# Full-height operands for the first layer's attention products

## The chip, the cores and the metric

The kernel runs on one core of a Trainium2 chip. The metric is the device time of one execution in microseconds (us), from the first to the last instruction with the little that lies around them. Of the core's engines, TensorE (PE in the profile, PEld for its weight loads) multiplies, VectorE (DVE) and ScalarE (ACT) work on its results, GpSimd (POOL) does some elementwise work and the indirect transfers, and SyncE (SP) issues most of the other transfers.

## The reference, cut to what matters

Two layers, each of cross attention and a mixture of experts, over x (4 batches of 512 tokens, 128 wide) with a context of 77 keys. There are 16 heads of 8.

```python
def layer(x, l):
    h = layernorm(x)
    q, k, v = heads(h @ Wq.T), heads(ctx @ Wk.T), heads(ctx @ Wv.T)   # 16 heads of 8
    s = q @ k.T / sqrt(8)
    if l == 0:
        p = softmax(s)
    else:
        s = where(mask == 0, -inf, s - slope[h] * (qpos - kpos))      # mask is all ones
        p = exp(s - max(s)) / (1 + sum(exp(s - max(s))))
    x = x + tanh(gx[l]) * ((p @ v) @ Wo.T + bo)                       # bo in layer 0 only
    h = layernorm(x)
    top2, idx = top_k(softmax(h @ router), 2)                         # 8 experts
    return x + tanh(gf[l]) * sum_k top2[k] * expert[idx[k]](h)        # 128 -> 512 -> gelu -> 128
```

## The kernel before

**Tiles.** The 16 heads lie in four groups of four (g). `qaug` holds the queries transposed, a batch and a group at a time: rows 0 to 31 and 32 to 63 hold the high part of the four heads' queries, rows 64 to 95 the low part, and in layer 1 rows 96 to 127 hold the position terms. `kaug` holds the keys in the same rows, 308 columns (4 heads by 77 keys) for each layer, group and batch, the columns spread so that a head's column has entries in that head's rows only. Both are of the type fp32r. In layer 0 the rows 96 to 127 of both were not used.

**Attention.** The 2048 tokens are taken in 8 units u of 256 tokens (two to a batch). For a unit TensorE does:
- `scores` (L882 in the profile): queries as weights, keys as moving columns, 8 products of 308 columns in four quarters, from which VectorE takes the maxima (L1216). In layer 1 each is followed by a mask product of the same 308 columns in bf16 (L885).
- `turn_maxima` (L900): turns the maxima, as a high and a low part, into rows 96 to 127, from where ScalarE copies them into `NM` (L654).
- `flipped` (L921, L923), 12 times two: the scores again with keys in the rows, `kaug` as weights of 103 columns and `qaug` as 256 moving columns (L921), and on top of it the product of the selectors `sel` with `NM` (L923), which takes off each head's maximum. ScalarE exponentiates each filled bank (L662). The selectors have the entries for the maxima in rows 96 to 127, and entries for the mask in rows 0 to 76, and `NM` rows 0 to 95 hold the mask terms in layer 1; as the mask is all ones, these are zeros there.
- `values` (L940), 48 products of 32 columns by 256, `out_product` (L1007, and in layer 0 a product of one row for the bias, L1009), `place`, `base` and `xn_turn` for the router and the next batch's queries.

The order is written out by hand: the scores of unit u+1 stand between the flipped products of unit u. All engines run their own list and wait on semaphores.

**Around it.** The rows of a later batch's queries are spread into `qaug` by 12 transfers of SyncE for each batch (`spread_q`, L372); in layer 0 another 32 of SyncE bring the position terms of the keys into `kaug` (L460), and ScalarE prepares the layer-1 keys in units 0 to 3 (L289, L647). GpSimd clears buffers at the start (L509 to L513), normalises batches 1 to 3 (L273) and copies the selectors (L559), on which the first `flipped` waits. After the attention comes the expert stage with 39 slots (L1093 to L1112), then the combination, then the second layer in the same form.

In layer 0 `scores` and the first product of `flipped` use 96 rows, the second product of `flipped` rows 96 to 127 alone; in layer 1 all use 128.

Of the kernel before, what the change touches and what calls it, by code (L numbers as in the profile page):

```python
# [34 lines left out]
B, Q, KV, D, H, HD = 4, 512, 77, 128, 16, 8  # L35
E, F, TOPK = 8, 512, 2
P = 128
# [98 lines left out]
def build(nc, x, ctxT, attnw, wo, bo, gates, posq, posk, mask, maskT, router, w1b, w2, consts, selects, out):  # L136
    ctx = ExitStack()
    with ctx:
# [5 lines left out]
        def sem(name):  # L144
            if name not in made:
                made[name] = ctx.enter_context(nc.semaphore(name))
            return made[name]
# [102 lines left out]
        def bank(n):  # L250
            return PS[:, 512 * n:512 * n + 512]
# [243 lines left out]
        @block.gpsimd  # L495
        def _(pool):
            chain = [0]

            def link(ins):

                chain[0] += 1
                ins.then_inc(sem("pool_chain"), 1)
                pool.wait_ge(sem("pool_chain"), chain[0])

            def apart(name, count):

                pool.wait_ge(sem(name), count)

            pool.memset(zeros[:, :], 0.0).then_inc(sem("zero_ready"), 1)  # L509
            pool.memset(vbd[:, :, :, :, :], 0.0).then_inc(sem("vbd_zero"), 1)  # L510
            pool.memset(onesb[:, :], 1.0).then_inc(sem("ones_ready"), 1)
            pool.memset(one[:, :], 1.0).then_inc(sem("one_ready"), 1)
            pool.memset(kaug[:, :, :, GK:KW].bitcast(F32), 0.0).then_inc(sem("kpad_ready"), 1)  # L513
            pool.wait_ge(sem("cst_in"), 16)
            pool.tensor_copy(identb[:, :], ident).then_inc(sem("identb_ready"), 1)
            pool.tensor_copy(trib[:, :], cst[:, C_TRI:C_TRI + P]).then_inc(sem("trib_ready"), 1)
            pool.tensor_copy(XR[:, :, :, D:ROW].rearrange("p t k o -> p (t k o)"), cst[:, C_TK:C_TK + PAIRS])\
                .then_inc(sem("ids_ready"), 1)

            guesses = [0]  # L520

            def finish_norm(t0, n, signal):

                guesses[0] += 1
                pool.wait_ge(sem("guess_ready"), guesses[0])
                normalise(pool, link, t0, n, signal)

            def finish_xm(l, u):

                pool.wait_ge(sem("seed_ready"), UNITS * l + u + 1)  # L530
                t0, n = 2 * u, 2
                newton(pool, link, t0, n, 1)
                link(pool.tensor_tensor(rstd[:, 2, t0:t0 + n], mv[:, t0:t0 + n, 0], rstd[:, 0, t0:t0 + n], ALU.mult))
                pool.tensor_scalar(rstd[:, 2, t0:t0 + n], rstd[:, 2, t0:t0 + n], -1.0, None, ALU.mult)\
                    .then_inc(sem(f"scale_ready{l}"), 1)
                apart(f"scale_ready{l}", u + 1)

            def scatter_rows(l, u):

                pool.wait_ge(sem("dest_ready"), UNITS * l + u + 1)  # L540
                for t in (2 * u, 2 * u + 1):
                    pool.wait_ge(sem("xr_ready"), NT * l + t + 1)
                    for k in range(TOPK):
                        pool.indirect_dma_start(xd, bass.IndirectOffsetOnAxis(ap=dest[:, t, k:k + 1], axis=0),  # L544
                                                XR[:, t, k, :], None).then_inc(sem(f"xd_in{l}"), 16)

            def dispatch(l):

                for u in range(UNITS):
                    if u < UNITS - 1:  # L550
                        finish_xm(l, u)
                    scatter_rows(l, u)

            pool.wait_ge(sem("norm_own"), 1)
            finish_norm(TPB, NT - TPB, "xn_pool")
            apart("xn_pool", B - 1)

            pool.wait_ge(sem("sel_in"), 16)
            pool.tensor_copy(sel[:, :, :].rearrange("p g c -> p (g c)"), selin).then_inc(sem("sel_ready"), 1)  # L559
            pool.wait_ge(sem("kpos_in"), 16)  # L560
            link(pool.tensor_copy(kpf, kpi))
            link(pool.tensor_scalar(kpf, kpf, cst[0:H, C_SL:C_SL + 1], None, ALU.mult))
            link(pool.tensor_copy(kph, kpf))
            pool.tensor_tensor(kpl, kpf, kph.bitcast(F32), ALU.subtract).then_inc(sem("kbias_ready"), 1)
            apart("kbias_ready", 1)

            for l in range(LAYERS):
                if l:

                    pool.wait_ge(sem("xd_in0"), 16 * PAIRS)  # L570
                    finish_norm(TPB, TPB, "xn_pool")
                    apart("xn_pool", B)
                    finish_norm(2 * TPB, NT - 2 * TPB, "xn_pool")
                    apart("xn_pool", 2 * (B - 1))

                dispatch(l)

                for s in range(SLOTS):
                    pool.wait_ge(sem("sid_ready"), SLOTS * l + s + 1)
                    pool.wait_ge(sem("y_ready"), SLOTS * l + s + 1)  # L580
                    pool.indirect_dma_start(yd[l], bass.IndirectOffsetOnAxis(ap=sidx[:, s:s + 1], axis=0),  # L581
                                            Yb[:, s % 4, :], None, bounds_check=TOPK * B * Q - 1,
                                            oob_is_err=False).then_inc(sem(f"scat{s % 4}"), 16)
# [218 lines left out]
        def _(pe):  # L802
# [52 lines left out]
            def scores(l, u, quarter):  # L855

                b, n = u // 2, 4 * u + quarter
                if n == 0:
                    if l == 0:
                        pe.wait_ge(sem("kaug_ready"), 1)  # L860
                        pe.wait_ge(sem("kaug_a"), 2)
                    else:
                        pe.wait_ge(sem("kaug_ready1"), JH)
                        pe.wait_ge(sem("kbias_in"), 16 * 2 * H)
                        pe.wait_ge(sem("maskb_ready"), 2)
                        pe.wait_ge(sem("identb_ready"), 1)
                if l and n == 4:
                    pe.wait_ge(sem("qlo_ready1"), 2)
                if n % 8 == 0:
                    if b:  # L870
                        pe.wait_ge(sem(f"qa_in{l}"), 16 * 3 * G * b)
                    else:
                        pe.wait_ge(sem(f"qlo_ready{l}"), 1)
                    if l:
                        pe.wait_ge(sem(f"pos_in{b}"), 16)
                K = P if l else 96
                t, hf = n // 2, n % 2
                if n >= 2:
                    pe.wait_ge(sem("max"), 4 * UNITS * l + n - 1)
                for g in (2 * hf, 2 * hf + 1):  # L880
                    at = P * (t % TPB)
                    last = pe.matmul(bank(g)[:, 0:GK], qaug[0:K, b % 2, g, at:at + P],  # L882
                                     kaug[0:K, l, B * g + b, 0:GK], start=True, stop=(l == 0))
                    if l:
                        last = pe.matmul(bank(g)[:, 0:GK].rearrange("p (j k) -> p j k", j=JH), identb[:, :],  # L885
                                         maskb[:, t, :].unsqueeze(1).to_broadcast([P, JH, KV]),
                                         start=False, stop=True)
                last.then_inc(sem("s_ps"), 1)
# [16 lines left out]
            def flipped(l, u, k):  # L905

                b, f = u // 2, FILLS * u + 1 + k
                c = k // 2
                if f >= 2:
                    pe.wait_ge(sem("ring"), FILLS * UNITS * l + f - 1)  # L910
                if k == 0:
                    pe.wait_ge(sem("ring"), FILLS * UNITS * l + FILLS * u + 1)
                    if u == 0:
                        pe.wait_ge(sem("sel_ready"), 1)
                        pe.wait_ge(sem("kpad_ready"), 1)
                K, low = (P, 0) if l else (96, 96)
                at = W2Q * (u % 2)
                for i in range(2):
                    g = 2 * (k % 2) + i
                    to = bank(4 + f % 2)[0:CH, W2Q * i:W2Q * i + W2Q]  # L920
                    pe.matmul(to, kaug[0:K, l, B * g + b, CH * c:CH * c + CH], qaug[0:K, b % 2, g, at:at + W2Q],  # L921
                              start=True, stop=False)
                    last = pe.matmul(to, sel[low:P, g, CH * c:CH * c + CH], NM[low:P, W2Q * u:W2Q * u + W2Q],  # L923
                                     start=False, stop=True)
                last.then_inc(sem("t_ps"), 1)

# [639 lines left out]
```

## Time and profile before

| | |
|---|---|
| median of 3 runs | 598.23 us (597.93 to 601.44) |
| profiled execution, device time | 595.26 us |
| its span | 593.3 us |
| mean granted TensorE clock | 0.757 of full speed |
| PE busy | 465.7 us (78%) |
| DVE, ACT, POOL busy | 305.6, 186.9, 194.9 us |

The span starts with the first instruction. The attention of layer 0 takes from about 39 to 225 us, its experts up to 340, the attention of layer 1 from about 367 to 466, its experts up to 577. The granted clock is given as a share of 2.4 GHz: 0.50 is the lower level, 1.2 GHz, and 1.00 the upper, 2.4 GHz.

### The profile page before, as it was taken

The numbers are of one execution on the slowest core, as the hardware profiler recorded it, in microseconds if no ns is written. First come the engines' busy times: TensorE is split into PE (matmuls) and PEld (weight loads), VectorE is DVE, ScalarE is ACT, GpSimd is POOL, SyncE is SP. The second block draws the span as 40 slices with busy tenths as digits, with TensorE's granted clock in tenths as the row PEclk, the third lists the DMA queues.
The fourth block names the chain that finished last, engine by engine and source line by source line (L and its number), as shares of the span: only waits on it lengthen the run. The fifth ranks groups of instructions, "written<-read, shape, count | busy, mean of one in ns | idle before, by whom it ended". The sixth has DMA issues, their size and how long they took to land.

```text
span 593.3 us, 10549 instructions
## 1 busy us (share of the span) xinstructions
PE 465.7 (78%) x3114; PEld 343.6 (58%) x3114; DVE 305.6 (52%) x1056; ACT 186.9 (31%) x347; POOL 194.9 (33%) x303
## 2 busy tenths in 40 slices
PE   4649999999999993189999717888999409999970
PEld 3325555555555552189898705666666308899870
DVE  4612232433433315256788556656668545666654
ACT  3513232433212132125422232324435312232223
POOL 2370000303303216233555503144334641444450
PEclk9856555557555555598999957989999857999995
DMA  8601102002030001476767381103120155776737
GB/s 196 118 6 30 25 0 55 18 0 73 21 143 19 9 10 45 152 207 201 214 190 230 117 280 39 45 10 90 31 80 23 33 157 144 219 207 213 229 95 213
DMA packets 61352, 62.06 MB, mean 105 GB/s; under 512 B 19740, under 2 KB 45490, under 8 KB 60882
## 3 DMA queue, kind: packets, MB, share of 16 engines
q1 hardware_dynamic: 53136, 51.06, 30.6%
q0 software_dynamic: 4544, 8.44, 4.2%
q10 hardware_dynamic: 3618, 1.91, 1.6%
q8 instruction: 27, 0.44, 0.3%
q14 instruction: 27, 0.22, 0.1%
HBM read 44.97 MB, written 12.23 MB: 96 GB/s over the span
## 4 chain that ended last, share of the span: by engine, by line
PE 56%; SPq 16%; DMA 8%; issue 8%; DVE 7%; ACT 2%; POOL 1%; POOLq 0%; DVEq 0%; ACTq 0%
PE PS L940 11%; PE PS L923 9%; PE PS L921 8%; SPq L409 6%; PE PS L1102 6%; PE PS L882 5%; PE PS L1112 4%; PE PS L1007 3%; DMA arenaA<-in_w1b 3%; SPq L417 3%; SPq L424 3%; DMA X<-in_x 3%; PE PS L1009 2%; PE PS L900 2%; PE PS L969 2%
## 5 line engine op out<-in xcount | busy, mean ns | idle before, releaser
L581 POOL DMA_INDIRECT yd<-arenaB,sidx x78 | 80.0, 1025 | 113.7 <-DVE arenaB L1469 101.2
L544 POOL DMA_INDIRECT xd<-XR,dest x64 | 63.1, 986 | 142.0 <-ACT XR L683 126.8
L1216 DVE TENSOR_REDUCE mx<-PS 128x8 f32<-128x616 f32 x64 | 50.6, 798 | 111.5 <-PE PS L882 83.3
L1102 PE MATMUL PS<-arenaB,arenaA 128*128 128x128 f32 x624 | 88.4, 287 | 10.5 <-DMA arenaA<-in_w1b 7.7
L777 ACT ACTIVATE arenaB<-arenaB 128x512 f32<-128x512 f32 x78 | 49.0, 630 | 130.7 <-DVE arenaB L1454 130.0
L1102 PEld LDWEIGHTS PS<-arenaB,arenaA 128*128 128x128 f32 x624 | 80.0, 201 | 14.8 <-DVE arenaB L1447 8.5
L1112 PE MATMUL PS<-W,arenaB 128*128 x624 | 84.7, 280 | 0.5 <-issue 0.4
L921 PE MATMUL PS<-qaug,kaug 96*103 96x256 f32 (+1 forms) x192 | 76.5, 410 | 8.7 <-issue 6.9
L1454 DVE TENSOR_TENSOR arenaB<-PS,arenaA 128x512 f32<-128x512 f32 x78 | 53.9, 691 | 47.5 <-PE PS L1102 47.1
L1112 PEld LDWEIGHTS PS<-W,arenaB 128*128 128x128 f32 x624 | 76.5, 193 | 1.5 <-issue 1.2
L923 PE MATMUL PS<-NM,sel 32*103 32x256 f32 (+1 forms) x192 | 74.4, 399 | 0.0
L882 PE MATMUL PS<-kaug,qaug 96*128 96x308 f32 (+1 forms) x128 | 49.7, 471 | 14.5 <-DVE qaug L1200 5.0
L662 ACT ACTIVATE arenaB<-PS 103x512 f32<-103x512 f32 x48 | 28.4, 596 | 89.0 <-PE PS L923 89.0
L921 PEld LDWEIGHTS PS<-qaug,kaug 96*103 96x103 f32 (+1 forms) x192 | 41.1, 214 | 23.3 <-issue 18.4
L923 PEld LDWEIGHTS PS<-NM,sel 32*103 32x103 f32 (+1 forms) x192 | 39.3, 205 | 23.0 <-issue 21.2
L662 ACT ACTIVATE arenaA<-PS 103x512 f32<-103x512 f32 x48 | 28.6, 596 | 72.1 <-PE PS L923 71.8
L1093 PE MATMUL PS<-cst,arenaA 128*128 128x128 f32 x78 | 22.3, 290 | 36.8 <-DMA arenaA<-xd 36.7
L882 PEld LDWEIGHTS PS<-kaug,qaug 96*128 96x128 f32 (+1 forms) x128 | 29.4, 258 | 22.5 <-issue 9.7
L261 POOL TENSOR_TENSOR misc<-misc 128x2 f32<-128x2 f32 (+3 forms) x23 | 4.6, 201 | 114.2 <-ACT misc L672 61.4
L1230 DVE RECIPROCAL arenaB<-PS 128x256 f32<-128x256 f32 x16 | 28.0, 1751 | 13.4 <-PE PS L940 13.4
L1093 PEld LDWEIGHTS PS<-cst,arenaA 128*128 128x128 f32 x78 | 11.6, 150 | 37.3 <-issue 36.8
L1447 DVE COPY arenaB<-PS 128x128 f32<-128x128 f32 x78 | 21.9, 281 | 18.1 <-PE PS L1093 17.4
(165 smaller groups left out, 627.3 us busy)
## 6 DMA issues: line engine op xcount, KB each, us to landing
arenaA<-in_w1b SPq DMA_DIRECT2D x78, 322.0 KB, 3.5
arenaA<-xd SPq DMA_DIRECT2D x78, 64.5 KB, 3.3
qaug<-arenaA SPq DMA_DIRECT2D x72, 64.0 KB, 2.0
W<-in_w SPq DMA_DIRECT2D x2, 2048.0 KB, 9.0
arenaA<-yd SPq DMA_DIRECT2D x16, 256.0 KB, 4.8
yd<-arenaB,sidx POOLq DMA_INDIRECT x78
xd<-zeros SPq DMA_DIRECT2D x16, 64.5 KB, 2.3
X<-in_x SPq DMA_DIRECT2D x4, 256.0 KB, 9.4
```

The lines of the kernel that those rows point to most:

```text
L544: pool.indirect_dma_start(xd, bass.IndirectOffsetOnAxis(ap=dest[:, t, k:k + 1], axis=0), XR[:, t, k, :], None).then_inc(sem(f"xd_in{l}"), 16)
L581: pool.indirect_dma_start(yd[l], bass.IndirectOffsetOnAxis(ap=sidx[:, s:s + 1], axis=0), Yb[:, s % 4, :], None, bounds_check=TOPK * B * Q - 1,
L662: act.activation(PTs[u % 2][:, 2 * k:2 * k + 2, :], bank(4 + (FILLS * u + 1 + k) % 2)[0:CH, 0:2 * W2Q].rearrange("p (m q) -> p m q", m=2), ...
L777: act.activation(ge[:, s % 4, :], hb[:, s % 2, :], ACT.Gelu_apprx_tanh)\
L882: last = pe.matmul(bank(g)[:, 0:GK], qaug[0:K, b % 2, g, at:at + P], kaug[0:K, l, B * g + b, 0:GK], start=True, stop=(l == 0))
L921: pe.matmul(to, kaug[0:K, l, B * g + b, CH * c:CH * c + CH], qaug[0:K, b % 2, g, at:at + W2Q], start=True, stop=False)
L923: last = pe.matmul(to, sel[low:P, g, CH * c:CH * c + CH], NM[low:P, W2Q * u:W2Q * u + W2Q], start=False, stop=True)
L940: last = pe.matmul(bank(6)[32 * g:32 * g + 32, W2Q * den:W2Q * den + W2Q], lhs, PTs[u % 2][:, G * c + g, :], start=(c == 0 and den == 0), ...
L1102: last = pe.matmul(bank(2 + s % 2)[:, P * n:P * n + P], WS[:, s % WRING, P * n:P * n + P], XT[:, s % 2, :], start=True, stop=True)
L1112: last = pe.matmul(bank(6 + s % 2)[:, 0:D], ge[:, s % 4, P * n:P * n + P], W2[:, bass.ds(at[s] + n * D, D)], start=(n == 0), stop=(n == FC ...
L1216: dve.tensor_reduce(m, s, AX.X, ALU.max).then_inc(sem("max"), 1)
L1454: dve.tensor_tensor(hb[:, s % 2, :].rearrange("p (n q) -> p n q", n=FC), bank(2 + s % 2).rearrange("p (n q) -> p n q", n=FC), WS[:, s % WR ...
```

## The change

In layer 0 the two score products and the selector product are issued over all 128 rows, as in layer 1. So that the added rows bring nothing into the sums, GpSimd clears them once at the start: rows 96 to 127 of `kaug`'s layer-0 columns (4928 elements in each of 32 rows), rows 96 to 127 of `qaug` (4096 elements each) and rows 0 to 95 of `NM` (2048 elements each). Each clearing waits for the one before it, the copies that follow on GpSimd wait for the last, and so does the first score product on TensorE. No product is added or dropped, and their columns stay as they were.

```diff
             pool.memset(kaug[:, :, :, GK:KW].bitcast(F32), 0.0).then_inc(sem("kpad_ready"), 1)
+            pool.wait_ge(sem("kpad_ready"), 1)
+            pool.memset(kaug[96:128, 0, :, 0:GK].bitcast(F32), 0.0).then_inc(sem("rows_zero"), 1)
+            pool.wait_ge(sem("rows_zero"), 1)
+            pool.memset(qaug[96:128, :, :, :].bitcast(F32), 0.0).then_inc(sem("rows_zero"), 1)
+            pool.wait_ge(sem("rows_zero"), 2)
+            pool.memset(NM[0:96, :].bitcast(F32), 0.0).then_inc(sem("rows_zero"), 1)
+            pool.wait_ge(sem("rows_zero"), 3)
             pool.wait_ge(sem("cst_in"), 16)
...
                         pe.wait_ge(sem("kaug_ready"), 1)
                         pe.wait_ge(sem("kaug_a"), 2)
+                        pe.wait_ge(sem("rows_zero"), 3)
...
-                K = P if l else 96
...
-                    last = pe.matmul(bank(g)[:, 0:GK], qaug[0:K, b % 2, g, at:at + P],
-                                     kaug[0:K, l, B * g + b, 0:GK], start=True, stop=(l == 0))
+                    last = pe.matmul(bank(g)[:, 0:GK], qaug[:, b % 2, g, at:at + P],
+                                     kaug[:, l, B * g + b, 0:GK], start=True, stop=(l == 0))
...
-                K, low = (P, 0) if l else (96, 96)
...
-                    pe.matmul(to, kaug[0:K, l, B * g + b, CH * c:CH * c + CH], qaug[0:K, b % 2, g, at:at + W2Q],
+                    pe.matmul(to, kaug[:, l, B * g + b, CH * c:CH * c + CH], qaug[:, b % 2, g, at:at + W2Q],
                               start=True, stop=False)
-                    last = pe.matmul(to, sel[low:P, g, CH * c:CH * c + CH], NM[low:P, W2Q * u:W2Q * u + W2Q],
+                    last = pe.matmul(to, sel[:, g, CH * c:CH * c + CH], NM[:, W2Q * u:W2Q * u + W2Q],
                                      start=False, stop=True)
```

The only list that gains rows is GpSimd's, at its start. Before (-) and after (+), with the line numbers of each kernel:

```order
 L512 MEMSET one 1x128
 L513 MEMSET kaug 128x32x2
-L515 CAST identb<-cst 128x128 [waits cst_in]
-L516 CAST trib<-cst 128x128
-L517 COPY XR<-cst 128x32
+L515 MEMSET kaug 32x16x308 [waits kpad_ready]
+L517 MEMSET qaug 32x4096 [waits rows_zero]
+L519 MEMSET NM 96x2048 [waits rows_zero]
+L522 CAST identb<-cst 128x128 [waits cst_in,rows_zero]
+L523 CAST trib<-cst 128x128
+L524 COPY XR<-cst 128x32
```

Three clearings stand ahead of the three copies; the next instruction on GpSimd, the first of the normalisation, waits for VectorE as before.

## Rows read from the trace of the kernel before

**Rows 1.** The page: the granted clock in 40 slices of the span.

```profile
PEclk9856555557555555598999957989999857999995
```

**Rows 2.** Stretches of both attentions: us, busy of each engine, PEclk, DMA, GB/s.

```profile
39.00:224.70 185.70, 183.37 (x817) 103.24 (x817) 57.85 (x189) 54.46 (x110) 30.98 (x62) 0.55 0.11 32
63.00:84.00 21.00, 21.00 (x88) 11.55 (x88) 7.55 (x23) 5.90 (x10) 0.00 (x0) 0.50 0.00 1
368.80:465.80 97.00, 86.78 (x836) 63.89 (x836) 60.04 (x209) 41.48 (x86) 35.91 (x76) 0.94 0.17 45
...
399.00:409.80 10.80, 10.80 (x113) 8.04 (x111) 6.82 (x27) 5.61 (x12) 2.33 (x7) 1.00 0.31 74
409.80:425.60 15.80, 12.45 (x110) 8.84 (x110) 9.83 (x29) 5.72 (x12) 6.05 (x11) 0.89 0.14 38
```

**Rows 3.** TensorE in order of time, layer 0: start, us, instruction.

```profile
63.08 0.53 PE L923 MATMUL PS<-NM,sel 32*103 32x256 f32 x1
63.54 0.54 PE L921 MATMUL PS<-qaug,kaug 96*103 96x256 f32 x1
...
66.36 0.88 PE L882 MATMUL PS<-kaug,qaug 96*128 96x308 f32 x2
...
67.38 0.54 PE L923 MATMUL PS<-NM,sel 32*103 32x256 f32 x1
...
73.08 0.82 PE L1007 MATMUL PS<-wox,arenaB 128*128 128x136 f32 x2
73.83 0.81 PE L1009 MATMUL PS<-box,one 1*128 1x136 f32 x2
...
88.68 0.36 PE L921 MATMUL PS<-qaug,kaug 96*103 96x256 f32 x1
88.97 0.36 PE L923 MATMUL PS<-NM,sel 32*103 32x256 f32 x1
```

**Rows 4.** A weight load of TensorE in layer 0, with the idle time before it.

```profile
64.01 0.24 PEld L923 LDWEIGHTS PS<-NM,sel 32*103 32x103 f32 x1 [0.22 <-issue]
```

**Rows 5.** TensorE in order of time, layer 1.

```profile
369.18 0.41 PE L923 MATMUL PS<-NM,sel 128*103 128x256 f32 x1
369.39 0.41 PE L921 MATMUL PS<-qaug,kaug 128*103 128x256 f32 x1
...
392.03 0.73 PE L1007 MATMUL PS<-wox,arenaB 128*128 128x136 f32 x4
392.51 0.39 PE L882 MATMUL PS<-kaug,qaug 128*128 128x308 f32 x1
...
404.34 0.39 PE L882 MATMUL PS<-kaug,qaug 128*128 128x308 f32 x1
...
404.90 0.39 PE L921 MATMUL PS<-qaug,kaug 128*103 128x256 f32 x1
```

**Rows 6.** GpSimd in order of time, the start.

```profile
0.86 2.66 POOL L510 MEMSET vbd<- 103x3072 f32 x1
...
23.60 0.20 POOL L261 TENSOR_TENSOR misc<-misc 128x12 f32<-128x12 f32 x1 [17.48 <-DVE misc L1172]
...
37.70 1.21 POOL L559 CAST sel<-arenaB 128x1236 fp32r<-128x1236 f32 x1
```

**Rows 7.** TensorE in order of time, the first score products.

```profile
25.91 1.37 PE L882 MATMUL PS<-kaug,qaug 96*128 96x308 f32 x4 [4.04 <-DVE qaug L1200]
```

**Rows 8.** ScalarE in order of time, the end of unit 0 of layer 0.

```profile
57.08 1.32 ACT L289 ACTIVATE kaug<-W,cst 96x1232 fp32r<-96x1232 f32 x1
58.42 1.50 ACT L647 ACTIVATE kaug<-cst 32x308 fp32r<-32x308 f32 x4
```

**Rows 9.** SyncE's own transfers in order of time, layer 0.

```profile
146.82 20.06 SPq L460 DMA_DIRECT2D kaug<-scratch  x32
```

**Rows 10.** TensorE where each expert stage begins.

```profile
250.05 0.66 PE L1093 MATMUL PS<-cst,arenaA 128*128 128x128 f32 x2 [17.37 <-DMA arenaA<-xd]
...
490.84 0.87 PE L1093 MATMUL PS<-cst,arenaA 128*128 128x128 f32 x2 [19.29 <-DMA arenaA<-xd]
```

## The prediction

> **What bounds the kernel now.** I read the row of the granted clock on the page first [rows 1]. It stands at 5 or 6 tenths in all but one of the slices that the first attention fills (the fourth to the fifteenth, of 14.8 us each) and at 9 and above over most of the second. The two attentions run the same code over the same number of tokens, so the next view is the table of stretches that sets them side by side [rows 2]. The first takes 185.7 us with TensorE busy 183.4 of them at a mean clock of 0.55. The second takes 97.0 us with TensorE busy 86.8 at 0.94. VectorE, ScalarE and GpSimd have 57.9, 54.5 and 31.0 us of work in those 185.7 us. So TensorE sets the end in layer 0, and almost nothing else does. The stretch from 63 to 84 us is the striking one: TensorE has no gap at all in 21 us, and the clock stays at the lower level, 1.2 GHz. The second attention at 399 to 409.8 us is just as free of gaps and has 2.4 GHz.
>
> The third view is TensorE in order of time, where I compare the starts of neighbours, since the ends are modelled. In layer 0, at the lower clock, a selector product of rows 96 to 127 and the following score product of rows 0 to 95 start 0.46 to 0.47 us apart (63.08 and 63.54) [rows 3]. The same two in layer 1, with all 128 rows and also at the lower clock, start 0.21 us apart (369.18 and 369.39) [rows 5]. 256 columns at 1.2 GHz are 0.213 us, so layer 1 streams without a hole and layer 0 pays 0.253 us more for each. The weight loads say what the 0.25 us is: a load in layer 0 takes 0.24 us and its unit idles 0.22 us before it, as long as the product before streams [rows 4]. Load and product take turns. They don't where neighbours use the same rows: from 66.36 to 67.38 us lie two products of 308 columns and one of 256, all on rows 0 to 95, in 1.02 us, against 0.73 us of streaming, so only about one such hole for three products [rows 3]. The hole belongs to the change of rows.
>
> **The change part by part.** All instructions of TensorE stay in number, order and columns. Two things change for them, and both are visible in layer 1.
>
> (1) The holes. There are 96 selector products in layer 0 and each has a change of rows ahead of it and one behind it: 192 holes. At the lower clock they are 192 x 0.253 = 48.6 us.
>
> (2) The clock. With the holes gone the products follow each other over the whole array, as in layer 1. There the clock is at the lower level at 369 us and at the upper one throughout 399 to 409.8 us [rows 2]. The added rows hold zeros, so zeros might not count as activity. Against that, in layer 1 rows 0 to 95 of `NM` are zeros too, and the mask products move zeros only. I take the clock of layer 1.
>
> I don't add (1) and (2), but take the attention of layer 1 as the pattern, since it has all waits at that pace, and correct it by what differs:
> - Pattern: 97.0 us, from the first flipped product to the last product of values [rows 2].
> - Without the mask products: four products, two of them masks, lie between 404.34 and 404.90 us [rows 5], 0.14 us each. 56 masks x 0.14 = -7.8 us.
> - With the bias products of one row (L1009): they stand between products of 128 rows and keep their changes of rows. At the lower clock two L1007 or two L1009 take 0.75 us (73.08 to 73.83) [rows 3], so eight take 3.0 us. The warm pitch of a pair with a hole is 0.29 us (88.68 to 88.97) against 0.467, so eight take about 3.0 x 0.62 = 1.9 us, where layer 1 has four in 0.48 us (392.03 to 392.51) [rows 5]. +1.4 for each of seven units, +9.8 us. Between +3.4 us (no hole, 4 x 0.12 us more a unit) and +17.6 (the cold pitch, 2.5 a unit).
> - Layer 1 has transfers of positions behind the queries; they hold back the scores of units 4 and 6. Unit 3 takes 15.8 us against 10.8 of the unit before it, the stall and the clock lost by it [rows 2]. In layer 0 there are none: -5.0 us; between 0, if the queries' own transfers are just as late, and -6.
> - ScalarE in units 0 to 3 of layer 0 also prepares the layer-1 keys, 1.32 + 1.50 = 2.8 us, between the last exponential and the copy of the maxima on which the next flipped products wait [rows 8]. TensorE has only the products of values and some small ones there, about 2 us at the upper clock. I take 1 us of waiting for each of four units, +4 us, between 0 and 4 x 2.8 = 11.
> - The router products of unit 0 and their waits on two copies: +1 us, between 0 and 2.
>
> 97.0 - 7.8 + 9.8 - 5.0 + 4 + 1 = 99.0 us in place of 185.7: 86.7 us less.
>
> (3) The clearings. GpSimd clears 3072 elements a row in 2.66 us [rows 6], 0.87 ns each. 4928 + 4096 + 2048 = 11072 elements are 9.6 us, from about 3.9 us (behind that one and three small ones) to 13.5 us. The row shows one pass over all rows at once, so I take the time by elements in a row; if the tiles of 32 rows went twice as slowly, the end would be 21.4 us. What hides it: GpSimd has nothing to do until 23.60 us, when VectorE releases it (an idle time of 17.5 us) [rows 6], and the score products, which now wait for the last clearing, start at 25.9 us [rows 7]. The three copies behind the clearings are used by nobody so early. The first flipped product waits for the selector copy (37.70 + 1.21 us), at the end of GpSimd's normalisation, which keeps its place. Cost 0. A part of VectorE's work for the first queries lies beside the clearings and may be slowed by them, and VectorE is what the score products wait for (4.04 us) [rows 7]; I bound that at a fifth of the clearings, 0 to 2 us, and take 0, as batches 1 to 3 arrive after them. If the cover were gone, each us of clearing would be a us of the end.
>
> (4) What is late next. SyncE issues the keys' positions (32 transfers, 20 us) [rows 9] behind the queries of batch 3, and the first expert weights behind these. The last batch's queries are made and spread in units 4 and 5 of 8, some 66 us into the pattern; 20 us more and the weights' landing stay inside 99 us and the 25 us of routing behind it. That tail is bound by GpSimd's scatters and transfers, and is the same at either clock: 224.7 to 250.05 us in layer 0, 465.8 to 490.84 us in layer 1 [rows 2, 10]. Experts and layer 1 don't change.
>
> The profiled execution took 595.26 us (span 593.3), the median is 598.23; 595.3 - 86.7 = 508.6, and against the median 598.2 - 86.7 = 511.5. I say 511.
>
> **Rules weighed against this.** The rows above say that a change of rows keeps the load from running under the product. The Trainium skill, "TensorE: Matmul & The Clock Gate", Part 3 (The mechanism), says the reverse, that a weight load overlaps running products only when its row group differs; by that rule the selector loads are the ones hidden now, and the change would hide nothing more. Layer 1's pitch of 0.21 us at full height contradicts it, and the trace decides. The same page (LDWEIGHTS) says that a load's time depends on its columns and not on its rows, and in its Part 1 that a busy engine is granted the full clock; by both together the change gives nothing, and 21 us without a gap at the lower clock [rows 2] speak against the second.
>
> **The rivals.**
> (A) The holes go, the clock stays. Zeros in a quarter or three quarters of the rows, or the one-row products and those of 8 columns, keep the engine at 1.2 GHz. For it: this stretch was busy and slow. Against: zeros in `NM` at the upper clock in layer 1. It gives 598 - 49 = 549 us.
> (B) Another engine binds. The pace of layer 1 becomes too fast for ScalarE's extra work, and each wait lets the clock fall, as in unit 3 of layer 1: the ends of the terms above, +7 and +5 us, and two or three falls of 2 us each: 511 + 18 = about 529 us.
> (C) The change doesn't do what it says: pitch and clock come from something else than rows, say the alternation of the operands, and all stays: 598 us. Against it stands only layer 1, which alternates the same operands.
> (D) Slower. As (C) on TensorE, and the clearings of 32 rows run at a third of the rate of the row of 103 partitions: they end at 3.9 + 29 = 33 us, the normalisation begins 9 us late and the first flipped product with it: 607 us. It decides from 23.6 us on; below this end the clearings are free. With the gain on TensorE in hand it would only mean 520.
>
> **How the numbers follow.** The forecast 0.77 (its terms' bounds make 502 to 524), B 0.11, A 0.07, C 0.02, D 0.01, and 0.02 for faster than 502, if the one-row products lose their holes and no copy is late. The lower end takes the bias products without holes (-6.4) and no wait for ScalarE (-4). Up to 532 us the forecast and most of B lie inside: the range is 501 to 532. About 1% is what a measurement of this kernel can tell from no change. Faster by more than 1% hold the forecast, B and A: 0.97; within 1% C: 0.02; slower D: 0.01.
>
> **What would show it.** In the changed profile the flipped products of layer 0 should start 0.21 us apart at the lower clock and about 0.12 at the upper one, the clock should be at 0.9 or more from a few us after the first of them, and the first expert row of layer 0 should start at about 163 us in place of 250. Clearings should end near 13.5 us and the first flipped product stay at 39.0 us. A clock of 0.5 with the pitch of 0.21 is A. Gaps ahead of the first flipped products of units 1 to 4, released by ScalarE's copy of the maxima, are B. A first flipped product after 39 us is the clearing's.

## The result, and the profile after

The changed kernel takes 517.71 us (516.17 to 520.71, 3 runs) against 598.23: ratio 0.8663, interval 0.8589 to 0.8737. On another occasion it took 517.72 against 599.11 (0.8628, 0.8573 to 0.8682). The forecast was 511, range 501 to 532. The profiled execution took 517.71 us, its span is 515.9 us. The ratios leave out runs that took over 1.5% longer than the fastest run of the same kernel, which below are two of the four of keys_late.

The page's row of the granted clock, to hold against [rows 1]:

```profile
PEclk9677898899975799999957979898995599999995
```

The slices are 12.9 us now; the fourth to the eleventh, 7 8 9 8 8 9 9 9, are the first attention. The stretches answer to [rows 2] (us, then PE, PEld, DVE, ACT and POOL busy, clock, DMA share, GB/s): the whole of it, the stretch from 63 to 84 us, units 2 and 3, and layer 1's attention.

```profile
40.20:142.60 102.40, 90.21 (x816) 67.13 (x816) 56.91 (x189) 53.18 (x109) 29.81 (x60) 0.93 0.20 58
63.00:84.00 21.00, 18.20 (x173) 13.08 (x169) 12.91 (x48) 12.88 (x25) 1.25 (x6) 1.00 0.16 39
71.80:84.70 12.90, 11.20 (x109) 8.23 (x107) 7.89 (x28) 8.45 (x17) 1.27 (x7) 1.00 0.26 63
84.70:99.30 14.60, 11.80 (x103) 8.71 (x104) 8.55 (x28) 8.56 (x17) 6.14 (x11) 0.88 0.06 20
286.20:384.00 97.80, 87.09 (x837) 63.48 (x837) 60.08 (x209) 41.37 (x87) 35.92 (x76) 0.93 0.17 44
```

The first attention has gone from 185.7 to 102.4 us, at 0.93 in place of 0.55, and the second is as it was (97.0 before). Where 21 us held 88 matmul records without a gap, they now hold 173.

TensorE in order of time, for [rows 3]: the pitch at the lower clock, the wait for the queries of batch 1, the output stage, and the three waits ahead of units 2 to 4.

```profile
40.27 0.51 PE L927 MATMUL PS<-qaug,kaug 128*103 128x256 f32 x1 [3.44 <-issue]
...
41.00 0.41 PE L929 MATMUL PS<-NM,sel 128*103 128x256 f32 x1
41.22 0.41 PE L927 MATMUL PS<-qaug,kaug 128*103 128x256 f32 x1
...
59.07 0.88 PE L889 MATMUL PS<-kaug,qaug 128*128 128x308 f32 x2 [3.00 <-DMA qaug<-arenaA]
...
71.28 1.10 PE L849 MATMUL PS<-xnT,aw 128*128 128x512 f32 x2 [1.80 <-ACT xnT L631]
...
76.23 0.50 PE L1013 MATMUL PS<-wox,arenaB 128*128 128x136 f32 x2
...
77.93 0.55 PE L889 MATMUL PS<-kaug,qaug 128*128 128x308 f32 x2
...
84.74 0.34 PE L927 MATMUL PS<-qaug,kaug 128*103 128x256 f32 x1 [1.74 <-ACT NM L661]
...
99.31 1.74 PE L849 MATMUL PS<-xnT,aw 128*128 128x512 f32 x2 [2.77 <-ACT xnT L631]
...
168.48 0.66 PE L1099 MATMUL PS<-cst,arenaA 128*128 128x128 f32 x2 [19.13 <-DMA arenaA<-xd]
```

A selector product and the score product behind it start 0.22 us apart at 1.2 GHz (41.00, 41.22), where they stood 0.46 apart. The first expert row comes at 168.48 us in place of 250.05, 81.6 us earlier. The span is 77.4 us shorter, so 4.2 us are given back later: 3.6 of them in layer 1's last expert stage, from its first row to the end of its last product of W (84.0 us in the profile of before, 87.6 here). That stage took 84.8 to 88.6 us in the traces of the twelve experiments, so before's profiled execution had a short one; it was also 3 us under its own median.

GpSimd and VectorE at the start, for [rows 6] and the fourth step of the prediction:

```profile
3.95 4.20 POOL L515 MEMSET kaug<- 32x4928 f32 x1
8.21 3.51 POOL L517 MEMSET qaug<- 32x4096 f32 x1
11.78 1.81 POOL L519 MEMSET NM<- 96x2048 f32 x1
...
24.84 0.21 POOL L261 TENSOR_TENSOR misc<-misc 128x12 f32<-128x12 f32 x1 [10.45 <-DVE misc L1178]
```

```profile
8.77 2.98 DVE L1175 TENSOR_SCALAR misc<-misc 128x4 f32<-128x4 f32 x1
11.78 1.83 DVE L1176 TENSOR_SCALAR misc<-misc 128x4 int32<-128x4 int32 x1
13.64 0.17 DVE L1177 TENSOR_SCALAR misc<-misc 128x4 f32<-128x4 f32 x1
```

The clearings took 9.5 us and ended at 13.6 us (9.6 and 13.5 were forecast). VectorE's two steps on four elements, 0.17 us otherwise, took 2.98 and 1.83 us and end when the second and the third clearing do (11.7 and 13.6 us).

### The profile page after: what moved, and what is told of

It reads as the page before. It is cut to its first block, busy times and chain, and to the rows that moved or that the text cites. A ratio compares the mean times of both kernels' runs of the same rounds, so it can differ in the third digit from the quotient of the medians.

```text
span 515.9 us, 10553 instructions
## 1 busy us (share of the span) xinstructions
PE 371.7 (72%) x3114; PEld 304.9 (59%) x3114; DVE 308.3 (60%) x1056; ACT 185.6 (36%) x347; POOL 204.3 (40%) x306
## 4 chain that ended last, share of the span: by engine, by line
PE 40%; SPq 18%; DMA 13%; issue 10%; DVE 9%; ACT 6%; POOL 3%; POOLq 0%; DVEq 0%; ACTq 0%
SPq L409 7%; PE PS L946 6%; PE PS L1108 6%; DMA arenaA<-in_w1b 5%; PE PS L927 4%; PE PS L889 4%; PE PS L929 4%; SPq L424 4%; PE PS L1118 3%; SPq L417 3%; POOL xd L551 3%; SPq L372 3%; PE PS L1013 2%; PE PS L892 2%; DMA aw<-in_attnw 2%
## 5 line engine op out<-in xcount | busy, mean ns | idle before, releaser
L1118 PE MATMUL PS<-W,arenaB 128*128 x624 | 82.5, 276 | 0.3 <-issue 0.2
L927 PE MATMUL PS<-qaug,kaug 128*103 128x256 f32 x192 | 60.1, 336 | 7.8 <-ACT NM L661 3.9
L889 PE MATMUL PS<-kaug,qaug 128*128 128x308 f32 x128 | 42.0, 404 | 16.9 <-DMA qaug<-arenaA 7.0
L929 PE MATMUL PS<-NM,sel 128*103 128x256 f32 x192 | 52.9, 298 | 0.0
L927 PEld LDWEIGHTS PS<-qaug,kaug 128*103 128x103 f32 x192 | 36.0, 187 | 11.6 <-issue 5.0
L889 PEld LDWEIGHTS PS<-kaug,qaug 128*128 128x128 f32 x128 | 25.4, 220 | 20.9 <-DMA qaug<-arenaA 7.4
L929 PEld LDWEIGHTS PS<-NM,sel 128*103 128x103 f32 x192 | 35.4, 185 | 1.3 <-issue 1.3
```

The source lines that it names most:

```text
L889: last = pe.matmul(bank(g)[:, 0:GK], qaug[:, b % 2, g, at:at + P], kaug[:, l, B * g + b, 0:GK], start=True, stop=(l == 0))
L927: pe.matmul(to, kaug[:, l, B * g + b, CH * c:CH * c + CH], qaug[:, b % 2, g, at:at + W2Q], start=True, stop=False)
L929: last = pe.matmul(to, sel[:, g, CH * c:CH * c + CH], NM[:, W2Q * u:W2Q * u + W2Q], start=False, stop=True)
L1118: last = pe.matmul(bank(6 + s % 2)[:, 0:D], ge[:, s % 4, P * n:P * n + P], W2[:, bass.ds(at[s] + n * D, D)], start=(n == 0), stop=(n == FC ...
```

## The experiments

Each was run beside the kernel before on the same chip. `R1`, `R2` and `R3` below are the rows that layer 0 uses of the score products, the first and the second flipped product; layer 1 keeps all 128. Length of the attention below means from the first flipped product to the start of the last eight value products (184.7 us before, 101.8 after).

**What makes the hole.** Two kernels give all three products the same rows, rows 0 to 95 or rows 96 to 127.

```diff
+ R1, R2, R3 = slice(0, 96), slice(0, 96), slice(0, 96)        # same96
+ R1, R2, R3 = slice(96, 128), slice(96, 128), slice(96, 128)  # same32
```

> In layer 0 all three products use rows 0 to 95, so the selector product multiplies cleared rows and no maximum is subtracted; the clearings and everything else are those of the changed kernel. Theory (the hole of 0.25 us belongs to a change of rows between neighbours): flipped products start 0.21 us apart at 1.2 GHz and 0.12 at 2.4 GHz, about 518 us if the clock is granted as with 128 rows, 545 to 560 if it is not. Rival (the hole belongs to every product that leaves rows of the array unused): 0.46 us apart as before, and about 590 to 598 us.

> In layer 0 all three products use rows 96 to 127 only, so the scores are products of zeros and only the selector product brings something in. Theory (hole by change of rows, and the clock by the rows in use): 0.21 us apart, no holes, but the clock stays at 1.2 GHz through most of layer 0: about 550 us. Rival 1 (hole by unused rows): 0.46 us apart, about 595 us. Rival 2 (the clock goes by the absence of holes, not by the rows): 0.21 and then 0.12 us apart at 2.4 GHz, about 518 us.

What they leave out: same96 takes off no maximum, which a softmax allows, and same32 has no scores. same96 took 522.04 us, same32 542.94 (one run each; 598.28 before). TensorE in same96 and then in same32, a piece at the lower clock:

```profile
66.83 0.41 PE L932 MATMUL PS<-NM,sel 96*103 96x256 f32 x1
67.05 0.41 PE L930 MATMUL PS<-qaug,kaug 96*103 96x256 f32 x1
```

```profile
68.64 0.41 PE L930 MATMUL PS<-qaug,kaug 32*103 32x256 f32 x1
68.85 0.41 PE L932 MATMUL PS<-NM,sel 32*103 32x256 f32 x1
```

0.21 to 0.22 us apart in both: neither 96 nor 32 rows make a hole by themselves. The theory's first half holds and both rivals on it fall. And same32 has the holes gone without the clock. Here are stretches of same32, after 39 us, with the clock before the last two columns:

```profile
63.00:84.00 21.00, 20.22 (x132) 12.74 (x130) 9.37 (x28) 8.94 (x18) 1.24 (x6) 0.66 0.09 23
40.00:171.50 131.50, 127.44 (x808) 85.68 (x810) 57.57 (x189) 53.59 (x110) 29.93 (x60) 0.62 0.16 45
```

TensorE issues the same products at the same columns, without holes and almost without gaps, and the clock is 0.62, not 0.93. Of the 83 us that layer 0's attention lost between before and after, about 53 come with the holes gone and the clock little changed (184.7 to 131.9, from 0.55 to 0.62), and about 30 more with the clock of the full rows (to 101.8).

Why the clock is low in same32 is not shown. Rows 96 to 127 of its queries and keys are cleared, so its scores are zeros, and with them the maxima: in layer 0 its score and selector products move zeros only. The 32 rows may be the reason, or the zeros. The attention of same96 took 107.0 us at 0.84, with zeros in its selector products only.

**Which half of the change does it.**

```diff
+ R1, R2, R3 = slice(0, 96), slice(0, 96), slice(0, 128)       # sel_full
+ R1, R2, R3 = slice(0, 128), slice(0, 128), slice(96, 128)    # scores_full
```

> Half of the change: the selector product uses all 128 rows, the two score products keep rows 0 to 95. Theory (a change of rows costs the hole, also where the row sets overlap): 0.46 us apart at 1.2 GHz, 0.29 at 2.4; more rows in use may lift the clock; 550 to 595 us. Rival (only disjoint rows, or only unused rows of the product itself, cost it): 0.21 us apart and 515 to 530 us.

> The other half: score products on all 128 rows, selector product on rows 96 to 127 alone. Theory (a change of rows costs the hole): 0.46 us apart at 1.2 GHz, 550 to 595 us. Rival (only disjoint rows cost it): 0.21 us apart, 515 to 530 us.

sel_full took 516.94 us (0.8632, 0.854 to 0.8725), scores_full 593.95 us (its two runs, 587.44 and 600.46, lie on both sides of before's 598.28). TensorE in sel_full at the upper clock, then in scores_full at the lower one:

```profile
64.98 0.28 PE L932 MATMUL PS<-NM,sel 128*103 128x256 f32 x1
65.10 0.29 PE L930 MATMUL PS<-qaug,kaug 96*103 96x256 f32 x1
65.22 0.28 PE L932 MATMUL PS<-NM,sel 128*103 128x256 f32 x1
```

```profile
67.32 0.54 PE L932 MATMUL PS<-NM,sel 32*103 32x256 f32 x1
67.79 0.54 PE L930 MATMUL PS<-qaug,kaug 128*103 128x256 f32 x1
```

Here my theory was too wide. Between 96 and 128 rows there is no hole (0.12 us apart); between 128 and rows 96 to 127, which lie inside them, there is (0.47). So not every change of rows costs, and disjoint rows aren't needed for it. What the four kernels leave is this: a hole stands between a product of one 32-row block and a product of more rows. What a product of 64 rows does was not tried. The selector product alone carries the gain; the score products' full height brings nothing that can be measured.

**Zeros.**

```diff
- pool.memset(qaug[96:128, :, :, :].bitcast(F32), 0.0)
+ pool.memset(qaug[96:128, :, :, :].bitcast(F32), 1.0)
```

> The changed kernel with the added rows of the queries filled with 1.0 instead of 0.0; the added rows of the keys stay zeros, so the sums are the same. Theory (TensorE's clock and pitch go by the rows that an instruction uses, not by what is in them): 515 to 520 us and the same clock over layer 0 (0.93). Rival (zeros count for less): the clock would rise earlier or hold better, 510 us or less.

519.95 us (0.867, 0.8595 to 0.8746), attention 101.3 us at a clock of 0.93: no difference. Moving ones in those rows against weights of zero count as zeros do. Rows in which both operands are nonzero were not tried, so this does not settle what the zeros do in same32.

**The clearings.**

```diff
  R1, R2, R3 = slice(0, 96), slice(0, 96), slice(0, 128)
+ pool.memset(NM[0:96, :].bitcast(F32), 0.0)     # alone, without those of kaug and qaug
```

> Only the selector product uses all 128 rows and only its moving rows 0 to 95 are cleared (1.8 us on GpSimd, before VectorE has its first data); the score products keep rows 0 to 95. Theory (the gain comes from the selector product leaving its 32 rows, and the clearings hold back VectorE's first steps by 4.6 us): flipped products as in the changed kernel, the first score product back at about 26 us instead of 30.5, and the first flipped product 1 us earlier, since that one waits for the selector copy: 514 to 517 us. Rival (the score products' full height is needed for the clock): 525 us or more.

521.38 us (518.92 to 523.89; 0.8704, 0.8634 to 0.8774). VectorE's stall is gone (0.17 us for each of those steps, and its first work done at 12.5 us in place of 16.9), but the score products start at 29.96 us, not at 26. TensorE shows why, here in nm_only and then in keys_late (below), which has all three clearings:

```profile
15.68 1.99 PE L819 MATMUL PS<-aw,scratch 128*77 128x128 f32 x8 [4.20 <-DMA aw<-in_attnw]
17.46 1.06 PE L837 MATMUL PS<-cst,XR 128*128 128x128 f32 x4
...
19.30 6.29 PE L852 MATMUL PS<-xnT,wq 128*96 128x512 f32 x8 [0.78 <-ACT xnT L627]
```

```profile
16.30 1.99 PE L823 MATMUL PS<-aw,scratch 128*77 128x128 f32 x8 [5.59 <-DMA aw<-in_attnw]
...
19.92 3.64 PE L856 MATMUL PS<-xnT,wq 128*96 128x512 f32 x8 [0.78 <-ACT xnT L631]
```

The second set of weights landed at 15.68 us, and everything behind it on TensorE was late. It landed at 13.47 in the profile of before and at 13.87 to 16.78 in all others. The eight products of the queries behind it took 6.29 us in nm_only, where the clock was 0.50 from 20 to 24 us, and 3.64 in keys_late, where it was 1.00. So keys_late began its score products at 27.94 us, 2 us before nm_only, with weights that landed later and two clearings more. The start of the score products (25.9 before, 27.9 to 30.7 in all others) moves with that transfer and that clock; what the clearings themselves add to it these traces don't part. Either way it is hidden, since the first flipped product waits for the selector copy (39.2 to 40.3 us in these traces). The first flipped product did come earlier (39.19 us against 40.27), but the expected gain in the time didn't show; attention took 105.8 us in this trace, at a clock of 0.88. It is no evidence against sel_full, which uses the same rows.

**ScalarE's key preparation.** Once behind the copy of the maxima, once in units 1 to 4 ahead of the exponential of the fifth bank.

```diff
-   if l == 0 and u < G: ... k_heads(act, 1, u); key_constants(u)      # before maxima(l, u + 1)
+   # keys_late: the same, behind maxima(l, u + 1) and xnT_copy
+   # keys_mid, ahead of exponent(l, u, 4):
+   if l == 0 and 1 <= u <= G: ... k_heads(act, 1, u - 1); key_constants(u - 1)
```

> The changed kernel with ScalarE's preparation of the layer-1 keys in units 0 to 3 moved behind the copy of the maxima (and of the next batch's activations). Theory (that 2.8 us holds back the first flipped products of units 1 to 4, and the gaps let the clock fall twice): the waits of 0.6, 1.8, 1.7 and 2.8 us shrink to at most 0.8, the clock over layer 0's attention rises above 0.95, 509 to 512 us. Rival (ScalarE then holds back the exponentials of the next unit instead): 516 to 520 us.

> The changed kernel with ScalarE's preparation of the layer-1 keys in units 1 to 4, ahead of the exponential of the fifth bank, where ScalarE idles 3.06 us in the trace of the changed kernel. Theory (the preparation costs because of its place, both ahead of the maxima and ahead of the exponentials): no wait of TensorE on the copy of the maxima over 0.8 us, layer 0's attention 97 to 99 us in place of 101.8, 512 to 516 us. Rival (the preparation isn't what costs; the clock falls as often): 517 to 521 us.

keys_late took 517.64 us (510.51 to 520.83; 0.8552, 0.8466 to 0.8637, from 510.51 and 515.13 alone). These times decide for neither the theory nor its rival. The profiled execution took 520.83 us, and its attention 107.2. The waits for the maxima that the preparation made are gone in it, but three new ones stand behind the exponentials that it now holds back, as the rival had it; two of them:

```profile
72.52 0.37 PE L927 MATMUL PS<-qaug,kaug 128*103 128x256 f32 x1 [1.56 <-ACT arenaA L669]
...
89.54 0.36 PE L927 MATMUL PS<-qaug,kaug 128*103 128x256 f32 x1 [1.66 <-ACT arenaB L669]
```

keys_mid took 511.78 us (510.55 to 513.04; 0.8524, 0.8471 to 0.8577). Who TensorE waited for between 35 and 140 us (total, times, longest), first in the changed kernel run again, then in keys_mid:

```profile
PE PS L849 <- ACT xnT L631: 3.6, 2, 2.8
PE PS L927 <- ACT NM L661: 2.9, 3, 1.7
```

```profile
PE PS L849 <- ACT xnT L631: 1.6, 2, 0.8
PE PS L927 <- ACT NM L661: 0.6, 1, 0.6
```

The attention took 97.9 us against 103.8 in that run of the changed kernel. 4.3 us are these waits; the clock was 0.91 in place of 0.89.

**The bias product and the selector copy.**

```diff
- last = pe.matmul(to, one[0:1, :], box[0:1, :], start=False, stop=True)
+ last = pe.matmul(to, one[:, :], box[:, :], start=False, stop=True)      # box_full; box rows 1 to 127 cleared
```

> The changed kernel with the bias product of layer 0 on all 128 rows as well (127 of them zeros). Theory (its one row makes the hole at each change between it and its neighbours): eight products of the output stage start within 1.0 us in place of 1.7, 0.75 us less in each of 8 units, 511 to 513 us. Rival (the hole belongs to its 136 columns in fp32, or the units wait for something else by then): 516 to 519 us.

508.77 us (506.94 to 510.47; 0.8474, 0.8413 to 0.8534). The output stage in its trace:

```profile
74.93 0.50 PE L1015 MATMUL PS<-wox,arenaB 128*128 128x136 f32 x2
...
75.87 0.53 PE L891 MATMUL PS<-kaug,qaug 128*128 128x308 f32 x2
```

0.94 us in place of 1.70 for the same eight instructions, and 96.2 us for the attention in place of 101.8 (the two medians lie further apart than those 5.6 us; the runs don't say by what). One row in 128 makes holes like 32 in 128.

```diff
+ pool.wait_ge(sem("sel_in"), 16); pool.tensor_copy(sel, selin)    # sel_early: ahead of finish_norm
```

> The changed kernel with GpSimd's copy of the selectors ahead of its normalisation in place of behind it. Theory (the first flipped product waits for that copy, so the clearings' and the transfers' delay of the score products is hidden behind it): the first flipped product at 37 us in place of 40.3, 514 to 517 us, and the score products' start becomes what counts. Rival (the next batch's tokens come later from GpSimd and TensorE waits there instead): 518 to 521 us.

514.81 us (510.43 to 517.71; 0.8597, 0.853 to 0.8665): the first flipped product at 35.94 us against 39.91. No wait for batch 1's tokens appeared. But the interval overlaps that of the changed kernel beside it (0.8573 to 0.8682), so a gain in the whole time isn't shown.

**Together.** These were run side by side.

> The changed kernel once more, on the chip of the three below, so that these have a neighbour to compare with: 516 to 521 us.

> All that helped, together: selector products on 128 rows, score products on 96 and only the selector product's moving rows cleared, bias products on 128 rows, key preparation in units 1 to 4, selector copy first. Theory: the gains add up, the first flipped product at 35 to 37 us, layer 0's attention 92 to 94 us, 500 to 505 us. Rival (they overlap, or batch 1's queries become late): 505 to 510 us.

The changed kernel took 517.72 us again (0.8628, 0.8573 to 0.8682), and best, which has sel_full's rows with the one clearing, box_full, keys_mid and sel_early, 504.2 us (498.64 to 505.44; 0.8374, 0.8304 to 0.8443). The intervals don't touch. Those of best and of box_full (0.8413 to 0.8534) overlap, so what the other parts add to box_full isn't shown. The attention of best starts at 34.71 us and takes 89.9 us:

```profile
34.71 0.54 PE L929 MATMUL PS<-qaug,kaug 96*103 96x256 f32 x1 [0.47 <-ACT NM L660]
...
53.77 0.76 PE L889 MATMUL PS<-kaug,qaug 96*128 96x308 f32 x2 [3.62 <-DMA qaug<-arenaA]
```

The stall for the queries of batch 1 is the largest one left in the first half of it.

## Why the prediction was right

- **TensorE bounds the first attention, and holes and clock are what it loses.** Right. same32 shows the holes gone with the clock still low; whether its 32 rows or its zeros keep the clock low stays open.
- **The hole belongs to the change of rows.** Right for the rows that this change removes, wrong as a rule: sel_full has 192 changes between 96 and 128 rows and no hole. By that rule sel_full was expected at 550 to 595 us, and it took 516.94. The forecast didn't suffer, because the change happens to remove every product of 32 rows among these.
- **The clock becomes that of layer 1.** Right: 0.93 against 0.94. The doubt that zeros might not count is answered for the added rows alone. Rival A, the holes gone and the clock left, priced at 549 us, is what same32 shows with 32 rows (542.94 us).
- **Bias products, +1.4 us a unit.** 1.70 us for eight against 1.9 forecast, so +1.2. The mechanism was confirmed by box_full.
- **No stalls for transfers in units 4 and 6.** Right: the only one is batch 1's, 3.0 us.
- **ScalarE's preparation, +4 us, 1 us a unit.** This term was too small. The waits ahead of units 1 to 4 are 0.62, 1.80, 1.74 and 2.77 us, against 0.78 that the second and fourth have anyway, so 5.4 us; and the clock fell twice behind them, 14.6 us for unit 3 against 12.9 for unit 2. keys_mid takes 4 to 6 us off the attention. The sum gave 99.0 us for the attention and 102.3 were measured; this term is the largest part of the difference.
- **Clearings free.** Right in the outcome: the first flipped product came 1.25 us later. But the reason given was incomplete. I bounded the slowing of VectorE at 2 us; it lost 4.5 us in two steps. What hid that is an idle time of VectorE, which waited for the rest of X before its next statistics, first in the kernel before, then in the changed one:

```profile
19.39 2.42 DVE L1159 BATCH_NORM_STATS2 misc<-X 128x6 f32<-128x128 f32 x12 [4.45 <-DMA X<-in_x]
```

```profile
20.63 2.42 DVE L1165 BATCH_NORM_STATS2 misc<-X 128x6 f32<-128x128 f32 x12 [0.56 <-DMA X<-in_x]
```

  The loss used up most of that time, and X landed 1.24 us later in this trace; this is what GpSimd's normalisation (24.84 us against 23.60) and the first flipped product pass on. In keys_late, where X was there in time, VectorE started at 19.99: 0.6 us are the clearings' own.
- **Nothing behind the attention moves.** The tail to the first expert row took 25.9 us against 25.4. The first expert row came at 168.48 us where about 163 were expected. The 4.2 us after it, discussed above, are spread from run to run, which the profile of before can't show alone. 86.7 forecast, less 1.3 at the start, 3.3 in the attention, 0.5 in the tail and 4.2 behind it, are 77.4 us, the difference of the spans.
- **The bounds.** The bounds given for the terms reach, all together, from 499 to 534 us and not from 502 to 524 as the prediction has it; by them its range of 501 to 532 covered nearly all of its own sum.
- **The Trainium skill's rules.** That a weight load overlaps running products only where the row group differs (the Trainium skill, "TensorE: Matmul & The Clock Gate", Part 3) is contradicted by same96 and same32, where the row group is the same and nothing holes, and by the kernel before, where rows 96 to 127 stand beside rows 0 to 95 and the pitch is 0.46 us. The same section of the Trainium skill also lets a load run ahead into a background weight buffer, and with this the pitch of 0.21 us on the same rows agrees. The Trainium skill's "GPSIMD Engine Reference" (Key points) says that GpSimd shares its SBUF interfaces with VectorE, with contention for some VectorE instructions; that the two stalled steps end with the clearings agrees with it, and the statistics ahead of them ran undisturbed beside a clearing.

## What to carry to other kernels

Compare the starts of neighbouring products with columns over clock before believing a busy TensorE: busy 100% at half the clock, with twice the pitch that the columns need, was worth 80 us here. If a product of few rows (1 or 32 here) stands between products of many, give it the height of its neighbours and clear the rest once; the neighbours themselves may stay at 96. And when the bounding engine gets twice as fast, put the other engines' side work where they idle, since each gap costs the wait and often the clock behind it.

## What the runs showed of the hardware

- At 1.2 GHz two products of 256 columns start 0.21 us apart on the same rows, and on 96 beside 128 rows without a hole; 0.47 us apart where one uses 32 rows of the other's 128 or the other 96.
- TensorE busy 127.4 of 131.5 us, its score and selector products on 32 rows and moving zeros, was granted 0.62 of the clock; with the same columns on 128 rows and real queries, keys and maxima in them, busy 90.2 of 102.4, 0.93. A busier engine had the lower clock, and whether by its rows or its zeros is open. The clock with 96 rows lay between (0.84 in one trace), but kernels of the same rows as the changed one gave 0.87 to 0.93, so this is no finding.
- A VectorE step on four elements took 2.98 us and ended with a GpSimd clearing (0.17 us without it, in nm_only), while its statistics ran beside one at their usual 0.87 us for four.
